# A four-stage sequence model: the mixer's dt chain first, gate tiles between x tiles, and expert-sum steps inside the expert choice

**Profile.** One profiled execution on the slowest core, in us unless ns is written; L12 is line 12 of the kernel. 1 busy time (PEld: TensorE's weight loads), 2 busy tenths in 40 slices (PEclk: granted clock), 3 DMA queues, 4 the chain that ended last, 5 costly groups with the idle time before them and its releaser, 6 DMA issues. The chain is left out here.

```text
span 4748.3 us, 83737 instructions
## 1 busy us (share of the span) xinstructions
PE 3472.9 (73%) x33216; PEld 2452.6 (52%) x33216; DVE 2994.4 (63%) x8142; ACT 1265.7 (27%) x3464; POOL 1531.7 (32%) x1460
## 2 busy tenths in 40 slices
PE   6789889887777787796777877887778777877000
PEld 3444578773433476693443376685443356767000
DVE  4643433257876766546777767636688666745888
ACT  2432322224422322222431322212441232222000
POOL 1111211013453432103446423201446242310776
PEclk9889888788898887798888988788889887878555
DMA  3111000124355332324346323214445432322888
GB/s 132 54 58 71 1 2 2 67 106 146 112 180 182 98 98 75 114 81 144 107 139 227 124 62 100 87 58 143 131 130 189 160 96 75 92 105 98 283 287 266
DMA packets 105887, 555.96 MB, mean 117 GB/s; under 512 B 19600, under 2 KB 19984, under 8 KB 97936
## 3 DMA queue, kind: packets, MB, share of 16 engines
q0 software_dynamic: 81920, 402.72, 27.5%
q1 hardware_dynamic: 20976, 143.08, 8.0%
q10 hardware_dynamic: 2592, 4.72, 0.3%
HBM read 541.54 MB, written 8.91 MB: 116 GB/s over the span
## 5 line engine op out<-in xcount | busy, mean ns | idle before, releaser
L1921 POOL DMA_INDIRECT ring<-experts_dram,idx x1024 | 1073.4, 1048 | 1536.6 <-DVE xr L1984 1188.6
L1984 DVE SCALAR_TENSOR_TENSOR xr<-ring,sum_w,xr 128x512 f32<-128x512 f32 x1024 | 780.7, 762 | 66.1 <-ACT sum_w L1946 57.2
L1956 DVE CUSTOM_DVE_ANT_0 ring<-ring,ht 128x256 f32<-128x256 f32 x1024 | 481.4, 470 | 99.5 <-DMA ring<-experts_dram,idx 93.9
L1179 PE MATMUL bank<-g_work 64*64 64x64 f32 x9728 | 339.4, 227 | 58.9 <-DVE g_work L1518 58.7
L653 ACT ACTIVATE s_pre<-bank,s_ncs 128x128 f32<-128x128 f32 x1024 | 287.8, 373 | 342.1 <-PE bank L506 200.9
L1179 PEld LDWEIGHTS bank<-g_work 64*64 64x64 f32 x9728 | 328.4, 142 | 71.5 <-DVE g_work L1518 69.3
L733 DVE TENSOR_TENSOR s_cv<-s_pre,s_g 128x512 f32<-128x512 f32 x256 | 209.9, 847 | 134.3 <-ACT s_pre L653 133.8
L1316 ACT COPY g_work<-bank 128x512 f32<-128x512 f32 x288 | 154.6, 589 | 467.3 <-PE bank L1179 467.3
L1518 DVE TENSOR_TENSOR g_work<-bank,level 128x512 f32<-128x512 f32 x160 | 103.0, 686 | 221.0 <-PE bank L1179 221.0
L517 PE MATMUL bank<-s_cv,s_xd 128*32 128x128 f32 x2048 | 126.5, 325 | 155.8 <-DVE s_cv L733 155.5
L1179 PE MATMUL bank<-g_work,slotB 64*64 64x64 f32 x5120 | 177.4, 227 | 51.6 <-issue 32.2
(11 more groups left out here) (328 smaller groups left out, 6935.2 us busy)
## 6 DMA issues: line engine op xcount, KB each, us to landing
ring<-experts_dram,idx POOLq DMA_INDIRECT x1024, 4.4
slotA<-w_xbc_dram SPq DMA_DIRECT2D x5, 2560.0 KB, 9.2
slotB<-w_z_dram SPq DMA_DIRECT2D x5, 2048.0 KB, 13.7
slotC<-w_o_dram SPq DMA_DIRECT2D x5, 2048.0 KB, 18.2
slotA<-w_qkv_dram SPq DMA_DIRECT2D x4, 2048.0 KB, 8.8
slotB<-w_qkv_dram SPq DMA_DIRECT2D x4, 2048.0 KB, 14.9
slotC<-w_z_dram SPq DMA_DIRECT2D x4, 2048.0 KB, 8.7
slotA<-w_o_dram SPq DMA_DIRECT2D x4, 2048.0 KB, 9.3
```

The costliest lines, as they stand in the source:

```text
L1179: return T.matmul(o[r, i * 64:(i + 1) * 64], left(r, n, i), right(r, n, i), start=True, stop=True)
L1921: self.nc.gpsimd.indirect_dma_start(out=self.s.rows[:, n % EBUF, i, :], out_offset=None, in_=self.d["experts"], in_offset=bass.IndirectOff ...
L1956: self.nc.vector.tensor_tensor_reduce(out=down, in0=down, in1=self.m.ht[:, t, :], scale=1.0, scalar=0.0, op0=ALU.mult, op1=ALU.add, accum_ ...
L1984: self.nc.vector.scalar_tensor_tensor(x, self.s.rows[:, n % EBUF, i, DP:], self.s.w[:, n % EBUF, i:i + 1], x, ALU.mult, ALU.add).then_inc( ...
```

**Timings so far.**

| what | value |
|---|---|
| median of 3 runs | 4741.49 us |
| the profiled execution, and its span | 4750.24 us, 4748.3 us |
| TensorE busy | 3472.9 us, 73% |
| VectorE busy | 2994.4 us, 63% |
| ScalarE busy | 1265.7 us, 27% |
| GpSimd busy | 1531.7 us, 32% |
| batch 2: mixer starts, scan starts | 2152.00 us, 2250.06 us |

**Reference program.**

```python
x = layernorm(x + L0_attn(x))   # state-space mixer: in-projection to z, xBC and dt; causal conv of 4 taps
                                # over xBC, silu; 64 heads, chunks of 128; gate silu(z), RMS norm, out-projection
x = layernorm(x + L0_ffn(x))    # weights rounded to float8_e4m3: down(silu(gate(x)) * up(x)), 1536 wide
x = layernorm(x + L1_attn(x))   # gated delta rule: qkv projection, conv of 4 taps, silu; 16 heads; out-projection
x = layernorm(x + L1_ffn(x))    # experts, below

# L1_ffn: 4096 experts, 8 heads, top 8 of each
h = silu(x @ W_up.T + b_up) @ W_down.T + b_down              # 256 wide
scores, idx = top_k(product-key scores of h @ W_q.T)         # 64 experts for each token
z = einsum('btd,bthkd->bthk', h, down_embed[idx])
out = einsum('bthk,bthkd->btd', silu(z * softmax(scores)), up_embed[idx])
```

**Change tried.**

- Mixer: ScalarE and VectorE do the dt chain before the conv tiles; TensorE does a gate tile after every second x tile, and the cumulative sums ahead of the first gate tile: x0, x1, z0, x2, x3, z1, to x8, x9, z4, then z5, z6, z7.
- Both convs: the first tap moves from VectorE to ScalarE.
- Sum steps: 5 steps of a batch's own sum and the last 11 of the batch before stand in the expert choice, with the normalisation of the finished sum. The other stages hold fewer: mixer head 12 (13 before), scan 25 (29), feed-forward 30 (32), delta conv and gate 16 (16), delta loop 29 (38).
- Steps in the scan and the delta loop add 1 to the exponential on ScalarE, not on VectorE.
- The last sum: the second add of each step becomes a matmul by a diagonal matrix that ScalarE makes, collected in PSUM.

```diff
-MIX_CONV, MIX_Z, MIX_TOP, MIX_OUT, MIX_NORM = 1, 1, 1, 2, 1
-MIX_GROUPS = (8, 10, 12, 14)
+MIX_TOP, MIX_OUT, MIX_NORM = 1, 2, 1
+MIX_PAIR = (1, 2, 2, 2, 2)
+MIX_LAST = 3
+MIX_GROUPS = (8, 11, 14)
...
-DELTA_LEVEL = [(1, 0)] + [(1, 1)] * (NT - 1)
+DELTA_LEVEL = [[(1, 0)] * (LEVELS - 2)] + [[(1, 1), (1, 0), (1, 0), (1, 0), (1, 1)]] * (NT - 1)
...
+NEW_STEPS, OLD_STEPS = 5, 11
...
# conv_tiles: VectorE
-            for k in range(TAPS):
+            for k in range(1, TAPS):
...
# mixer: TensorE
+                for kind, c in mixer_order():
+                    if kind == "x":
...
+                    else:
+                        if c == 0:
+                            pe.wait_ge(sem("s_adt"), 1)
...
# mixer: ScalarE
+                act.wait_ge(sem("s_dt_abs"), 1)
+                chain.step(A(dte[:], dte[:], ACT.Exp))
+                A(dte[:], dte[:], ACT.Ln, bias=1.0).then_inc(sem("s_dt_ln"), 1)
...
+                for c in range(XBC_T):
+                    before_conv(c)
+                    if c == 1:
...
+                    if c >= 2:
+                        after_conv(c - 2)
+                    if c % 2:
+                        beside.act(act, MIX_PAIR[c // 2])
+                        gate(c // 2)
...
# experts: ScalarE
                 for t in range(NT):
                     for r in range(NU):
+                        if before and t == 0:
+                            before.act(act, 1)
                         up(t, r)
+                        if before and t == 0:
+                            before.act(act, 1)
+                        if before and t == 1 and r == 0:
+                            before.act(act, OLD_STEPS)
+                            nc.scalar.preload_act_table_set(LN_EXP)
+                            before.rstd(act)
+                        if t >= 2 and r == 0:
+                            after.act(act, 2)
...
# experts: VectorE
+                if before:
+                    before.dve(dve, OLD_STEPS)
+                    before.normalise(dve)
                 for t in range(NT):
                     choose(t)
+                    if t == 0:
+                        share(0)
+                        dve.wait_ge(sem("e_xr"), 1)
+                        after.dve(dve, 2)
+                    if t == 1:
+                        after.dve(dve, NEW_STEPS)
...
# last_sum: TensorE and ScalarE
+                nc.tensor.matmul(part[t][:], diag[:, n % 2, :], s.s.rows[:, n % EBUF, 1, DP:],
+                                 start=(e == 0 or n == s.first), stop=(e == NEG - 1)).then_inc(sem("t_part"), 1)
...
+                A(diag[:, n % 2, :], m.ident[:], ACT.Copy, scale=s.s.w[:, n % EBUF, 1:2]).then_inc(sem("t_diag"), 1)
```

More of the change, by code:

```diff
@@ L196, in program @@
         with nc.Fori(1, BATCH) as b:
-            before = ExpertSum(nc, d, b - 1, out, m, sem, [*range(MIX_SCAN, MIX_STEPS), *range(STEPS - DELTA_LOOP, STEPS)])
+            end = STEPS - OLD_STEPS
+            scan = [*range(NEW_STEPS + MIX_SCAN, NEW_STEPS + MIX_STEPS), *range(end - DELTA_LOOP, end)]
+            before = ExpertSum(nc, d, b - 1, out, m, sem, scan, NEW_STEPS, STEPS, "t")
             batch(b, before, before)
-        last_sum(nc, ExpertSum(nc, d, BATCH - 1, out, m, sem, range(0)))
+        last_sum(nc, ExpertSum(nc, d, BATCH - 1, out, m, sem, (), NEW_STEPS, STEPS, "t"), m, sem)
 def col(m, name, i):
@@ L334, in heads, with conv_tiles @@
     return ap.rearrange("p (h n) -> p h n", h=h)
-def conv_tiles(nc, dve, chain, sem, tag, tiles, pre, cv, m, wname, bname, ready, between):
+def conv_tiles(nc, dve, chain, sem, tag, tiles, pre, cv, m, wname, between):
     for c0 in range(0, tiles, 2):
         last = {}
-        for k in range(TAPS):
+        for k in range(1, TAPS):
             for c in (c0, c0 + 1):
@@ L345, in conv_tiles @@
                 w = col(m, wname, c * TAPS + k)
[L346 to L353, removed]
+                if k == 1:
+                    dve.wait_ge(sem(f"{tag}_tap"), c + 1)
+                else:
+                    chain.after(last[c])
+                ins = nc.vector.scalar_tensor_tensor(o, i, w, o, ALU.mult, ALU.add)
+                if k < TAPS - 1:
                     last[c] = chain.tick(ins)
                 else:
[L356 to L361, removed]
+                    ins.then_inc(sem(f"{tag}_cv"), 1)
         between()
@@ L378, in norm_tail, with mixer_order @@
     dve.wait_ge(act_done, t + 1)
-    nc.vector.tensor_scalar(x[:, t, :], y, mv[:, 0:1], rs, ALU.subtract, ALU.mult).then_inc(sem(f"{tag}_ln"), 1)
+    nc.vector.tensor_scalar(x[:, t, :], y, mv[:, 0:1], rs, ALU.subtract, ALU.mult)
+def mixer_order():
+    order = []
+    for c in range(XBC_T):
+        order.append(("x", c))
+        if c % 2:
+            order.append(("z", c // 2))
+    return order + [("z", c) for c in range(XBC_T // 2, INNER_T)]
 def mixer_heads(g):
@@ L457, in _ @@
[L457 to L472, removed]
@@ L580, in _ @@
             def _(act):
-                chain = Chain(act, sem("s_act"))
+                chain = m.act_chain.on(act)
                 A = nc.scalar.activation
+                act.wait_ge(sem("s_dt_abs"), 1)
+                chain.step(A(dte[:], dte[:], ACT.Exp))
+                A(dte[:], dte[:], ACT.Ln, bias=1.0).then_inc(sem("s_dt_ln"), 1)
                 act.wait_ge(sem("s_pad"), 1)
[L584 to L594, removed]
@@ L595, in _, with before_conv @@
-                for c in range(INNER_T):
-                    beside.act(act, MIX_Z)
+                def before_conv(c):
+                    act.wait_ge(sem("s_mm"), c + 1)
+                    if c >= 4:
+                        act.wait_ge(sem("s_cv"), c - 3)
+                    A(pre[:, c % 4, TAPS - 1:], bank[c % 2][:], ACT.Identity, bias=col(m, "b_xbc", c)).then_inc(sem("s_pre"), 1)
+                    act.wait_ge(sem("s_pre"), c + 1)
+                    if c >= 4:
+                        act.wait_ge(sem("s_silu"), c - 3)
+                    A(cv[:, c % 4, :], pre[:, c % 4, 0:SEQ], ACT.Identity, bias=col(m, "cb0", c),
+                      scale=col(m, "cw0", c * TAPS)).then_inc(sem("s_tap"), 1)
@@ L597, in _, with after_conv, gate @@
+                def after_conv(c):
+                    act.wait_ge(sem("s_cv"), c + 1)
+                    A(xc[:, c, :], cv[:, c % 4, :], ACT.Silu).then_inc(sem("s_silu"), 1)
+                def gate(c):
                     act.wait_ge(sem("s_z_mm"), c + 1)
                     A(zs[:, c, :], bank[2 + c % 2][:], ACT.Silu, bias=m.bz[:, c:c + 1]).then_inc(sem("s_z"), 1)
+                for c in range(XBC_T):
+                    before_conv(c)
+                    if c == 1:
+                        act.wait_ge(sem("s_dec_in"), 1)
+                        tot = bank[5][:, NT * NH0:].rearrange("p (t h) -> p t h", t=NT)
+                        A(ecs[:], bank[5][:, 0:NT * NH0].rearrange("p (t h) -> p t h", t=NT), ACT.Exp)
+                        A(eend[:], tot, ACT.Exp).then_inc(sem("s_cs_used"), 1)
+                        A(dec[:], dec[:], ACT.Exp).then_inc(sem("s_dec"), 1)
+                        act.wait_ge(sem("s_csT_mm"), 1)
+                        nc.scalar.copy(csT[:, 0, :], bank[6][:]).then_inc(sem("s_cs_hi"), 1)
+                    if c >= 2:
+                        after_conv(c - 2)
+                    if c % 2:
+                        beside.act(act, MIX_PAIR[c // 2])
+                        gate(c // 2)
@@ L599, in _ @@
+                for c in (XBC_T - 2, XBC_T - 1):
+                    after_conv(c)
+                for c in range(XBC_T // 2, INNER_T):
+                    beside.act(act, 1)
+                    gate(c)
+                nc.scalar.preload_act_table_set(LN_EXP)
                 act.wait_ge(sem("next_o_in"), 16)
@@ L670, in _ @@
             def _(dve):
-                chain = Chain(dve, sem("s_dve"))
+                chain = m.dve_chain.on(dve)
                 V = nc.vector
@@ L695, in _ @@
                 V.tensor_tensor(csT[0:NH0, 1, :], rest[0:NH0, :], second, ALU.subtract).then_inc(sem("s_csT"), 1)
+                pair = iter(MIX_PAIR)
+                conv_tiles(nc, dve, chain, sem, "s", XBC_T, pre, cv, m, "cw0", lambda: beside.dve(dve, next(pair)))
+                beside.dve(dve, MIX_LAST)
                 dve.wait_ge(sem("s_csT"), 1)
@@ L877, in _ @@
             def _(act):
-                chain = Chain(act, sem("f_act"))
+                chain = m.act_chain.on(act)
                 A = nc.scalar.activation
@@ L903, in _ @@
             def _(dve):
-                chain = Chain(dve, sem("f_dve"))
+                chain = m.dve_chain.on(dve)
                 V = nc.vector
@@ L1274, in _ @@
             def _(act):
-                chain = Chain(act, sem("g_act"))
+                chain = m.act_chain.on(act)
                 A = nc.scalar.activation
@@ L1391, in _ @@
             def _(dve):
[L1392 removed]
+                chain = m.dve_chain.on(dve)
                 V = nc.vector
[L1394 to L1395 removed]
```

(117 more changed lines are left out.)

111 lines of the change are left out of this document (60 added, 51 removed).

**Outcome.** Run time went down by 4.2%.

The changed kernel takes 4549.72 us (median of 4 runs, 4545.69 to 4553.52) against 4748.09 us for the kernel before (median of 4): a ratio of 0.9583, 95% interval 0.9559 to 0.9606, so 198.4 us less. The profiled execution has a span of 4548.3 us, 200.0 us less than that of before.

A forecast was written before the change was run, and what follows sets the result against it. Stages bound by hand-overs between TensorE, VectorE and ScalarE, the tail by GpSimd; three batches save 114 us, batch 0 16, the tail 30, together 160 us, giving 4580 us, range 4490 to 4670.

The forecast's parts named there:

- the 2.88 us that it takes in the tail: Price of a moved sum step, read in the tail before the change: 368 us for 128 steps.
- half a step in the loop: Delta loop: VectorE works 33.08 of 40 us, so a removed step gives about half its 2.88 us; 13 us.
- 26 us for loop, scan and feed-forward together: Per batch: 13 us from steps leaving the delta loop, 13 from those leaving scan and feed-forward.
- The mixer head: Starting the dt chain first, mixing gate tiles in and moving first taps saves 12 us per batch.
- the first taps in the head: Mixer head: a first tap of 541 ns taken from VectorE in ten tiles, part of the 12 us per batch.
- In the delta projection they were forecast to give 6 us a batch: Delta conv: sixteen first taps taken from VectorE save 6 us per batch.
- charged 8 us for ScalarE's waits between evacuations: Expert choice: ScalarE now waits for sum steps between evacuations; a cost of 8 us per batch.
- the feared other side: Sixteen steps stall TensorE 46 us per expert choice, loop and scan give nothing: near 4790 us; slower had chance 0.05.
- The tail: Last 368 us, GpSimd the bound: five steps fewer give 14 us, the shorter add perhaps 16; 30 us.
- a shorter VectorE step would still give 16 us: Tail: taking one add per step from VectorE saves perhaps 16 us, though GpSimd is left as the bound.
- Batch 0: Has only the mixer head and the taps to gain from: 16 us.
- the normalisation: Normalisation of the finished sum, moved out of the delta loop, saves 2 us per batch.

**Why the prediction came out as it did.**

The forecast was 4580 us, between 4490 and 4670, 160 us saved; measured were 4549.72 us and 198.4 us saved. The main cause is the one it named, but one term was missing and several were mis-sized, some of them against each other.

**The main cause: sum steps moved from stages that VectorE paces to one where it was idle.** With only the sixteen steps put back, the kernel took 4652.93 us, 103.2 us more: over half of the 198.4 us. Some 10 us of that are batch 0's, which has no sum steps but pieces of weight rounding that the same constants place; about 85 us, 80 of them in batches 1 to 3, are the steps', still the largest part. The delta loop works in levels, each a product on TensorE that VectorE masks. Before, in batch 2, VectorE comes to the second to fifth level of the last three token tiles without any wait; after, with one step in most levels, it waits for TensorE in four of these twelve levels:

```profile
2842.77 1.28 DVE L1518 TENSOR_TENSOR g_work<-bank,level 128x512 f32<-128x512 f32 x2
...
2853.77 1.28 DVE L1518 TENSOR_TENSOR g_work<-bank,level 128x512 f32<-128x512 f32 x2
...
2865.56 1.29 DVE L1518 TENSOR_TENSOR g_work<-bank,level 128x512 f32<-128x512 f32 x2
```

```profile
2727.24 1.28 DVE L1548 TENSOR_TENSOR g_work<-bank,level 128x512 f32<-128x512 f32 x2
...
2736.64 1.29 DVE L1548 TENSOR_TENSOR g_work<-bank,level 128x512 f32<-128x512 f32 x2 [1.29 <-PE bank L1210]
...
2747.13 1.29 DVE L1548 TENSOR_TENSOR g_work<-bank,level 128x512 f32<-128x512 f32 x2 [1.80 <-PE bank L1210]
...
2756.09 1.28 DVE L1548 TENSOR_TENSOR g_work<-bank,level 128x512 f32<-128x512 f32 x2
```

Levels came 11.0 and 11.8 us apart and come 9.4, 10.5 and 9.0 us apart. Busy time of the engines over the whole delta loop of batch 2 (VectorE's is the third after the length): the kernel after, then with the sixteen steps back, then with the add of 1 back on VectorE:

```profile
2647.07:3002.75 355.68, 291.88 (x4962) 256.82 (x4969) 204.07 (x514) 94.84 (x245) 87.01 (x80) 0.81 0.27 80
...
2698.34:3070.14 371.80, 296.61 (x4962) 261.28 (x4969) 226.94 (x601) 98.60 (x263) 97.55 (x90) 0.81 0.29 87
...
2668.49:3030.31 361.82, 297.17 (x4962) 261.25 (x4969) 209.69 (x543) 88.94 (x216) 86.56 (x80) 0.79 0.26 78
```

Nine steps are 22.9 us of VectorE's work there and 16.1 us of the loop's time; the rest is waited. So in scan and loop a step taken out gives back only a part of the 2.88 us that it takes in the tail: 16.6 us a batch for nine steps in the loop (1.8 each), 5.1 for four in the scan (1.3 each). In the feed-forward it gives back all of it: 6.3 us for two. The forecast of half a step in the loop, and 26 us for loop, scan and feed-forward together, was right in kind and near in size: 28.0 us.

**The term that was missing: the shorter step was not priced.** The diff also takes the add of 1 from VectorE in every step that stays in the scan and the loop. The forecast counted steps that left and passed over this. With that one instruction of 0.19 us back on VectorE the kernel took 4585.38 us (one execution): 35.7 us more, 12.0 us a batch in scan and loop for 54 steps, which is the instruction's full time or a little more. In the loop of batch 2 VectorE works 5.6 us more with it and the loop is 6.1 us longer, so nothing of it is waited off, while of whole steps a part is. A likely reason, not tested by itself, is that an instruction less is time less as long as VectorE is the engine that the others wait for, and that a whole step less runs into the next engine's wait.

That these 35.7 us are close to the whole shortfall of 38 is in part luck, since the other misses mostly cancel: the expert choice cost less than charged (16 us in three batches) and the scan gained some more, the taps and the tail gave less (12 and 8 us).

**The mixer head** was forecast 12 us a batch shorter and is 12.7; with its old order back it took 98.1 us instead of 85.7. The wait for the dt chain behind all tiles, 9.09 us, was read rightly: with only the chain first and the gate tiles left behind the x tiles the head took 89.2 us. The part of the working that counted on the first taps in the head failed: with the taps back on VectorE the head took 85.9 us, 0.2 more. In the delta projection they were forecast to give 6 us a batch; with them back it took 151.6 us, 1.9 more, and kernels with the taps on ScalarE scatter from 148.2 to 151.4. VectorE's work there fell by 5.9 us from before to after as a mean of three batches (107.9 to 102.0), but its idle time rose by 3.9: VectorE is not the only engine that those tiles wait for.

**The expert choice** was charged 8 us for ScalarE's waits between evacuations; it grew by 2.6 us, and with the steps put back it was 2.4 us shorter. VectorE's idle time there took sixteen steps almost free. So the feared other side, a full 46 us in each expert choice, did not come.

**The tail** was forecast 30 us shorter and is 22.2; in five more profiles of kernels with the same or nearly the same tail it is 22.5 to 30.2 us shorter than before, so the size is uncertain and the working is not. That GpSimd would be the bound was right; that a shorter VectorE step would still give 16 us contradicts it, and it gave nothing: with both adds on VectorE the kernel took 4548.39 us (one execution, 1.3 us less), and 100 us of the tail held 74 gathers either way. What shortened the tail, as far as counts show, is that 238 gathers are left in it and not 256: five steps are done earlier, and the first four of the rest are gathered ahead, in the expert choice; the forecast counted only the five. At the rate of before (352.2 us from the first of 256 gathers to the start of the last, 1.38 us each) 18 fewer make 24.9 us; the tail's first gather starts 3.3 us later behind the last matmul, which takes some back.

**Batch 0** was forecast 16 us shorter and is 13.9, but only 6.6 us of it are its mixer head; 7.5 are its delta loop, which scatters by 8 us between profiles of the same code. That this term came out near is luck.

Put together, the parts put back one by one sum to 103.2 + 53.2 + 35.7 + 11.5 - 1.3 = 202 us against 198.4 measured. Some 37 us of this sum (10.5, 16 and 11) are batch 0 and scatter, so the agreement is closer than its parts deserve. Two things stay open: about 3.4 us a batch of the scan's gain (14.4 less 5.1 and 5.9), which is little more than the scatter of 2.2, and what the normalisation gave by leaving the loop, which was forecast at 2 us and not run by itself; the loop's gain of 21.4 us is used up by moved steps and shorter steps (22.7).

**What to carry to other kernels.**

Work that is spread as filler over several stages should stand where its engine is idle beside a full one; the stage's busy times show that, and the price of a filler step has to be read in each stage, since here it was worth 0.15 us in the expert choice, 1.3 in the scan, 1.8 in the delta loop and 3.1 in the feed-forward. A diff that moves filler and also shortens it has two terms: an instruction taken from the pacing engine counted in full here, times the number of steps that stay. Where one engine already fills a stage (GpSimd's gathers in the tail), relieving another gives nothing; the number of its instructions is what counts.

**What the runs showed of the hardware.**

GpSimd's rate of gathers is its own: 74 in 100 us of the tail, with VectorE busy 62.55 or 85.15 us and TensorE busy 75.30 or 0, each gather some 1.06 us with a gap of 0.30 us to the next. The transfers do not seem to set it either: ahead of the tail in the kernel after, 522 gathers follow the one before by less than 0.4 us and start 1.34 us behind it on average, as in the tail (1.37), though the DMA engines are busy 0.27 and 0.36 of the time in the stretches of loop and expert choice shown above, and 0.86 in the tail. The Trainium skill, Perfetto Trace Analysis, section "DMA Instruction — SWDGE (GPSIMD)", says that such an instruction's end in the profile is the end of descriptor generation and not of the data's movement. The trace agrees: a gather on GpSimd takes about 1 us, and the page of the profile before gives 4.4 us from its issue to the landing of the rows.

The matmul that replaced the add took two records of 1101 ns each in the tail, where a record of the same shape in the mixer head took 0.45 us (7.13 us for 16). TensorE stood idle for 22.29 us before the first of them. Its records show it busy 75.30 of the 100 us shown above, where the granted clock is 0.50, the level of 1.2 GHz; in the mixer head's stretch (2150 to 2158 us) it is 1.00. The kernel's time did not show it: the two records of a step, 2.2 us, fit into the 2.7 us that its two gathers take.
